# Late expert tiles, gathers, outer products and step order rearranged in a two-layer kernel on one core

**Profile.** How to read it: one execution, slowest core, us unless ns; L and a number is a source line. 1 busy time by engine, 2 the same in 40 slices (tenths; PEclk the granted TensorE clock), 3 DMA queues, 4 the chain that set the end, 5 groups by cost and what they waited for, 6 DMA issues and landing times.

```text
span 571.4 us, 9435 instructions
## 1 busy us (share of the span) xinstructions
PE 480.6 (84%) x2788; PEld 343.7 (60%) x2788; DVE 400.0 (70%) x1127; ACT 266.3 (47%) x635; POOL 302.1 (53%) x286
## 2 busy tenths in 40 slices
PE   1899999899999999999943537888989898888974
PEld 1899999788888989999722203233433443434333
DVE  5998686215678789788874741987767686877772
ACT  0335653566565665676411333644545454525100
POOL 6000005655565666573006779698989889654200
PEclk9999999899999999999978577897979899979985
DMA  8992001184645753633162210001010101000000
GB/s 183 249 286 75 1 1 32 34 230 131 143 131 181 213 172 111 202 48 55 48 192 58 55 48 7 0 10 46 10 46 11 46 14 43 0 18 1 18 18 20
DMA packets 58224, 45.54 MB, mean 80 GB/s; under 512 B 9664, under 2 KB 54464, under 8 KB 58176
## 3 DMA queue, kind: packets, MB, share of 16 engines
q1 hardware_dynamic: 51504, 33.41, 20.5%
q0 software_dynamic: 4608, 9.45, 7.6%
q10 hardware_dynamic: 2064, 2.10, 1.1%
HBM read 35.30 MB, written 9.63 MB: 79 GB/s over the span
## 4 chain that ended last, share of the span: by engine, by line
PE 68%; POOL 9%; DVE 7%; ACT 6%; issue 5%; DMA 3%; SPq 1%; ACTq 0%; POOLq 0%; DVEq 0%
PE psum L706 12%; PE psum L695 12%; PE psum L789 10%; POOL w_sb L478 6%; PE psum L558 4%; PE psum L793 4%; PE psum L559 4%; PE psum L609 2%; PE psum L660 2%; PE psum L771 2%; PE psum L682 2%; ACT mid L1008 2%; DMA toep<-impulse_responses 2%; PE psum L809 2%; PE psum L813 1%
## 5 line engine op out<-in xcount | busy, mean ns | idle before, releaser
L445 POOL DMA_INDIRECT xt<-rows,source x64 | 63.1, 987 | 121.0 <-DVE source L1222 69.9
L478 POOL DMA_INDIRECT w_sb<-slots_out,pos x64 | 70.2, 1098 | 46.5 <-DMA slots_out<-xt 27.9
L706 PEld LDWEIGHTS psum<-w_sb,mid 128*128 128x128 f32 x640 | 77.6, 192 | 2.0
L695 PE MATMUL psum<-xT,mid 128*128 128x256 f32 x320 | 77.5, 386 | 1.1 <-ACT mid L931 0.6
L706 PE MATMUL psum<-w_sb,mid 128*128 x640 | 77.7, 275 | 0.0
L1378 DVE TENSOR_TENSOR toep<-psum,xn_all 128x1024 f32<-128x1024 f32 x32 | 38.2, 1214 | 49.5 <-PE psum L789 30.0
L931 ACT ACTIVATE mid<-psum,b_sb 128x256 f32<-128x256 f32 x160 | 63.2, 478 | 5.5 <-PE psum L695 1.6
L695 PEld LDWEIGHTS psum<-xT,mid 128*128 128x128 f32 x320 | 58.8, 194 | 8.2 <-issue 1.7
L558 PE MATMUL psum<-big 128*128 128x128 f32 (+5 forms) x224 | 46.0, 288 | 12.9 <-POOL big L403 11.9
L559 PE MATMUL psum<-big 128*128 128x128 f32 (+2 forms) x224 | 44.5, 281 | 0.0
L558 PEld LDWEIGHTS psum<-big 128*128 128x128 f32 x224 | 35.5, 199 | 13.1 <-POOL big L399 11.8
(11 more groups left out here) (211 smaller groups left out, 1030.1 us busy)
## 6 DMA issues: line engine op xcount, KB each, us to landing
big<-impulse_responses SPq DMA_DIRECT2D x4, 2048.0 KB, 10.6
toep<-impulse_responses SPq DMA_DIRECT2D x3, 2048.0 KB, 11.1
w_sb<-in_w SPq DMA_DIRECT2D x8, 512.0 KB, 8.8
slots_out<-xt SPq DMA_DIRECT2D x7, 512.0 KB, 3.8
x_all<-in_x SPq DMA_DIRECT2D x4, 512.0 KB, 6.4
rows<-xn_all SPq DMA_DIRECT2D x4, 512.0 KB, 6.0
toep<-impulse_responses ACTq DMA_DIRECT2D x1, 2048.0 KB, 9.2
out_x<-mid SPq DMA_DIRECT2D x8, 256.0 KB, 2.3
```

Source lines behind the costliest of these rows:

```text
L445: pool.indirect_dma_start(out=xt(j)[:, q, :], out_offset=None, in_=xn_dram.ap(), in_offset=bass.IndirectOffsetOnAxis(ap=source[:, MQ * j + ...
L478: pool.indirect_dma_start(out=dst[:, t, :], out_offset=None, in_=slots_out.ap(), in_offset=bass.IndirectOffsetOnAxis(ap=pos[:, k, t:t + 1] ...
L695: last = mm(bank[h][:, MW * c:MW * c + MW], w1s[:, j % 2, f:f + P], xT[:, j % 2, :], start=True, stop=True)
L706: last = mm(bank[2 + j % 2][:, P * q:P * q + P], hT[:, j % 2, c, P * q:P * q + P], w2_sb[:, bass.ds(e, 1), c, :].rearrange("p a d -> p (a ...
```

**Old kernel.**

| what | value |
|---|---|
| time, median of 3 runs | 573.21 us (572.64 to 574.22) |
| profiled execution, time | 573.15 us |
| its span | 571.4 us |
| busy: PE / DVE / POOL / ACT | 480.6 / 400.0 / 302.1 / 266.3 us |
| mean granted TensorE clock | 0.921 |

**Task.**

```python
xn = layernorm(x)
x = x + ssm(xn) + moe(xn)             # layer 0
xn = layernorm(x)
x = x + linear_attention(xn) + low_rank_ffn(xn)   # layer 1

def ssm(x):                            # linear recurrence per channel, state of 16
    xg = x * sigmoid(x @ Wg.T + bg)
    s = s @ A[d] + xg_t * Bp[d]; y = s . Cp[d] + Dp * xg_t
    return layernorm(y + xg) * gamma + beta

def moe(x):                            # 8 experts, top 2 of them per row
    out = gelu(x @ w1[e] + b1[e]) @ w2[e] + b2[e]
    expert_out = layernorm(x + out) * gamma[e] + beta[e]
    return sum_e gates[:, e] * expert_out

def linear_attention(x):               # 16 heads of 8; feature(a) = a + 1 if a > 0 else exp(a)
    Q, K, V = feature(x @ Wq), feature(x @ Wk), x @ Wv
    Z = 1 / (Q . cumsum(K) + 1e-6)
    return (Q @ causal_running_sum(K^T V)) * Z @ Wo + bo

def low_rank_ffn(x):
    return gelu(x @ U1 @ V1 + b1) @ U2 @ V2 + b2
```

**Patch.** The tiles from 28 on (`LATE`) are stored as one batch of four and four pairs. For tiles 28 to 37 DVE only subtracts the mean and multiplies by the inverse root (`normal_rows`); POOL then multiplies by the expert's gamma and adds beta (`scale`). Tiles 38 and 39 stay with DVE. Channel group 5 of the recurrence moves between the expert tiles, and the input copy of group 7 moves from DVE to ACT. In layer 1 POOL gathers two groups (16 gathers) before the first outer products instead of four (32), and one group in each of steps 0 to 5 instead of steps 1 to 4. `outer` calls of a step are no longer interrupted by `roots`. On DVE `read_out(g, 0..1)` and `feature` come first in a step. On PE `turned_rows(m)` comes before `running(n, 0..1)`, and `hidden_all(m)` before `combined(g)`.

```diff
+LATE = MTILES - 12
+LAST = MTILES - 2
-BATCHES = [(j, 4) for j in range(0, MTILES - 4, 4)] + [(MTILES - 4, 2), (MTILES - 2, 2)]
-CONV_AFTER = {7: 0, 11: 1, 15: 2, 20: 3, 25: 4}
+BATCHES = [(j, 4) for j in range(0, LATE + 4, 4)] + [(j, 2) for j in range(LATE + 4, MTILES, 2)]
+CONV_AFTER = {7: 0, 11: 1, 15: 2, 20: 3, 25: 4, 36: 5}
-BACK_AFTER = {9: 0, 13: 1, 17: 2, 22: 3, 27: 4}
+BACK_AFTER = {9: 0, 13: 1, 17: 2, 22: 3, 27: 4, 38: 5}
...
# SP
-                sp.wait_ge(s_st_ready, j + n)
+                if LATE <= j < LAST:
+                    sp.wait_ge(s_late_ready, j + n - LATE)
+                else:
+                    sp.wait_ge(s_st_ready, j + n if j < LATE else LATE + j + n - LAST)
...
# POOL
+            def scale(j):
+                e = pool.value_load(eid[0:1, j:j + 1], min_val=0, max_val=E - 1)
+                pool.wait_ge(s_e_ready, j - LATE + 1)
+                rows = xt(j)
+                chain.mark(pool.tensor_tensor(rows, rows, egam[:, bass.ds(e, 1), :].broadcast_to([P, MQ, D]), ALU.mult))
+                chain.wait()
+                pool.tensor_tensor(rows, rows, ebet[:, bass.ds(e, 1), :].broadcast_to([P, MQ, D]), ALU.add).then_inc(s_late_ready, 1)
             for j in range(MTILES):
                 if j + 4 < MTILES:
                     fetch(j + 4)
                 shift(j)
+                if j == LATE + 7:
+                    scale(LATE)
+                    scale(LATE + 1)
+                if j == LATE + 8:
+                    scale(LATE + 2)
+                    scale(LATE + 3)
+                if j == LATE + 10:
+                    scale(LATE + 4)
+                    scale(LATE + 5)
+            for j in range(LATE + 6, LAST):
+                scale(j)
...
-            for t in range(TILES // 2):
+            for t in range(2 * GT):
                 gather(t)
-            outer(0, 0)
-            outer(0, 1)
+            for q in range(GT):
+                outer(0, q)
             roots(1, 3 * GT)
-            outer(0, 2)
             base(2)
-            outer(0, 3)
+            for t in range(2 * GT, 3 * GT):
+                gather(t)
             for n in range(1, GROUPS):
                 m = n + 1
-                outer(n, 0)
-                outer(n, 1)
+                for q in range(GT):
+                    outer(n, q)
                 if m < GROUPS:
                     roots(m, 2 * GT if m + 2 < GROUPS else GT)
-                outer(n, 2)
-                outer(n, 3)
                 if m + 1 < GROUPS:
                     base(m + 1)
-                if n <= 4:
-                    for t in range(GT):
-                        gather(TILES // 2 + GT * (n - 1) + t)
+                if n <= 5:
+                    for t in range(GT * (n + 2), GT * (n + 3)):
+                        gather(t)
...
# PE
-            convolve(5)
+            convolve(6)
             pe.wait_ge(s_hid_ready, 2 * MTILES)
-            convolve(6, 0)
-            back(5)
-            convolve(7, 5)
+            convolve(7, 0)
+            back(6)
             pe.wait_ge(s_xT_ready, MTILES)
-            back(6, 4, 1)
-            back(7, 7, 2)
+            back(7, 4, 1)
...
                 if g >= 0:
                     running(g, 2)
                     running(g, 3)
+                if m < GROUPS:
+                    turned_rows(m)      # was the first line of projections(m)
                 if n < GROUPS:
                     running(n, 0)
                     running(n, 1)
...
                 if m < GROUPS:
                     low_rank(m)
+                    hidden_all(m)
                 if g >= 0:
                     combined(g)
                 if m < GROUPS:
-                    hidden_all(m)
                     back_rank(m)
...
# ACT
                 if j in CONV_AFTER:
                     convolved(CONV_AFTER[j])
+                    if CONV_AFTER[j] == 5:
+                        toeplitz(act, 7)
+                        copy(xc[1][:, :, :], xg_all[:, :, 7 * CHD:8 * CHD].rearrange("p t d -> p d t")).then_inc(s_xc_ready, 1)
...
# DVE, expert tiles
+            def normal_rows(j):
+                for q in range(MQ):
+                    i, rows = MQ * (j % 4) + q, xt(j)[:, q, :]
+                    last = v.tensor_scalar(rows, rows, mvm[:, i, 0:1], rsm[:, i:i + 1], ALU.subtract, ALU.mult)
+                last.then_inc(s_e_ready, 1)
...
-                if j > 3:
+                if j == LATE + 3:
+                    roots(LATE, 4)
+                elif LATE + 3 < j < LAST:
+                    if j < LATE + 6:
+                        normal_rows(2 * j - LATE - 8)
+                        normal_rows(2 * j - LATE - 7)
+                    if j % 2:
+                        roots(j - 1, 2)
+                        normal_rows(j - 1)
+                        normal_rows(j)
+                elif j < LAST and j > 3:
...
             roots(MTILES - 2, 2)
-            dve.wait_ge(s_ssm_done, 6)
-            channels(7, 1)
             scaled(MTILES - 2)
             scaled(MTILES - 1)
...
# DVE, a step of layer 1
-                    read_out(g, 0)
-                    read_out(g, 1)
+                read_out(g, 0)
+                read_out(g, 1)
+                if front:
+                    feature(n, 0)
+                    feature(n, 1)
                 if norm:
                     dve.wait_ge(s_base_ready, m - 1)
                     outputs(m, 0)
...
                 if g:
                     weigh(g)
-                if front:
-                    feature(n, 0)
-                denominator(g)
-                if front:
-                    feature(n, 1)
-                guard(g)
                 if norm:
                     collected(m, ahead)
+                denominator(g)
+                if norm:
+                    spread_of(m, GT + GT * len(ahead))
+                guard(g)
+                fold(g, 0)
                 invert(g)
+                fold(g, 1)
                 if g:
                     delivered(g - 1)
-                if norm:
-                    spread_of(m, GT + GT * len(ahead))
-                if g:
-                    read_out(g, 0)
-                    read_out(g, 1)
-                fold(g, 0)
-                fold(g, 1)
                 read_out(g, 2)
                 read_out(g, 3)
```

More of the change, by code:

```diff
@@ L115, in two_layer_kernel @@
         hT = mid[:, 0:2048].rearrange("p (s c t) -> p s c t", s=2, c=FC)
-        conv = [mid[:, i:i + 1024].rearrange("p (k t) -> p k t", k=CHD // 4) for i in (3072, 0, 1024)]
+        conv = [mid[:, i:i + 1024].rearrange("p (k t) -> p k t", k=CHD // 4) for i in (3072, 0)]
         w1s = mid[:, 2048:3072].rearrange("p (s f) -> p s f", s=2)
@@ L260, in two_layer_kernel @@
         s_st_ready = sem("st_ready")
+        s_e_ready = sem("e_ready")
+        s_late_ready = sem("late_ready")
         s_ssm_done = sem("ssm_done")
@@ L823, in projections @@
             def projections(n):
-                turned_rows(n)
                 pe.wait_ge(s_n_T, n + 1)
@@ L828, in projections @@
                     projected(n, q)
+            turned_rows(0)
             projections(0)
@@ L899, in convolved @@
                 act.wait_ge(s_ssm_done, g + 1)
-                if 0 < g < 6:
+                if 0 < g < 7:
                     act.wait_ge(s_back_done, g)
@@ L951, in _ @@
                     convolved(CONV_AFTER[j])
+                    if CONV_AFTER[j] == 5:
+                        toeplitz(act, 7)
+                        copy(xc[1][:, :, :], xg_all[:, :, 7 * CHD:8 * CHD].rearrange("p t d -> p d t")).then_inc(s_xc_ready, 1)
                 if j in BACK_AFTER:
                     recurred(BACK_AFTER[j])
-            convolved(5)
-            toeplitz(act, 7)
+            convolved(6)
             act.wait_ge(s_o_done, MTILES)
[L958 to L962, removed]
+            convolved(7, 0, 1)
+            recurred(6)
+            recurred(7, 4)
             def evicted(n, q):
@@ L1331, in _ @@
                         scaled(j - 4)
-                    elif j < MTILES - 1:
+                    else:
                         scaled(j - 4)
[L1334 to L1340, removed]
+                        if j == LATE + 2:
+                            scaled(j - 3)
+                if j in BACK_AFTER and BACK_AFTER[j] < 5:
                     g = BACK_AFTER[j]
```

**Effect.** Change in run time: +4.0%.

| | before | changed |
|---|---|---|
| time, median of 4 runs | 573.72 us | 596.72 us |
| ratio, 95% interval | | 1.0401 (1.0369 to 1.0432) |
| profiled execution, time | 573.15 us | 597.99 us |
| its span | 571.4 us | 596.3 us |
| mean granted TensorE clock | 0.921 | 0.894 |

What follows compares the result with a forecast made beforehand. The prediction took DVE's late scaling, then the features, to limit the start, and nearly full POOL and PE to hold the steady step. It summed 573.2 - 13 + 3 = 563 us, with a range of 554 to 572 us.

Steps and rivals of the forecast that it cites:

- The late expert tiles: Last expert tiles: halving DVE's late scaling ends the tail sooner, first gather 6 us earlier, near 296 instead of 302.4 us.
- The first outer products: Start of layer 1: with 16 gathers first, features become the limit; another 14 us gained, 20 us earlier together.
- 13 us were to remain at the second step: Second step: 20 us gained, 12 us paid back in gathers, 5 us of POOL waiting gone, so 13 us remain.
- paid back by gathers: Gathers moved into the steps: 1.5 us each, 12 us a group; group 2's stand before the outer products of group 1.
- The steady step: Steady step of layer 1: keeps its length of 28.2 us, since POOL and PE are both nearly full.
- At the end 3 us: End of kernel: transposes ahead of two running sums of 5 us give back about 3 us net of the hidden copy.
- The strongest way to end slower: Six steps: late gathers and PE standing at transposes add 2.7 us each, about 576 us; slower overall had chance 0.10.

**Why the prediction was wrong.**

The forecast was 563 us with a range of 554 to 572 us, faster. Measured were 596.72 us against 573.72 us before, slower by 4.0% (3.7 to 4.3%).

**The cause of the outcome.** DVE's features and output adds, which read two operands from SBUF, are held up while POOL runs an outer product, some of them for its whole length. POOL's new order (gathers one group later, four products in a block, the roots behind them) lets the second feature and the first four output adds of a group begin just as the products do. They then take 5.6 and 5.5 us instead of 0.7 and 1.1 us, the statistics come late, POOL waits up to 6.3 us in each step for them, and the next group's transposes wait in turn. Two runs show it. With the products replaced by memsets of nearly the same duration (2.27 against 2.45 us), which only write, in the same order and with the same waits, the changed kernel took 558.65 us, 38.1 us less, while the same replacement in the kernel before saved 6.0 us. With POOL's layer-1 order alone put back as it was, the changed kernel took 569.85 us, 26.9 us less and 1.1% below the kernel before (ratio 0.9891).

A lower TensorE clock is not the cause. The mean granted clock did fall, from 0.921 to 0.894, but the steps differ at the same clock too: a step of the kernel before took 28.2 us at 0.88, one of the changed kernel 32.1 us at 0.87. What the clock's further fall adds (0.81 in the step of 32.6 us) was not separated.

The Trainium skill, page "SBUF — State Buffer", section "Who interferes with whom", says that a DVE instruction with two SBUF inputs contends with a GpSimd instruction that reads SBUF, but not with one that only writes it. These runs agree: the adds took 1.0 us in the mean in the changed kernel and 0.34 us with its products replaced by memsets. Applied to the change beforehand, the rule would have asked which DVE instructions fall under the products.

**Point by point.**

- *The late expert tiles were to bring the first gather 6 us forward.* It came at 303.95 us instead of 302.41 us. With this part alone the kernel took 574.80 us, ratio 0.9999. By the trace, POOL's work of 0.72 us a piece, the scaling among it, stretches DVE as well: links of DVE's chain of roots beside it took 0.65 to 0.67 us instead of 0.16. PE stood 4.4 us for one residual, and the loop, with one convolution more, ended 12 us later. That used up what DVE's shorter tail brought; no run separates the stretch from the added convolution.
- *The first outer products were to start 20 us earlier.* They started 14.6 us earlier (328.70 instead of 343.30 us): the 6 us of the first gather are missing and 1.5 us more, but some 2 us came back, since the first product needs only the first of the two features. The mechanism was right: the features became the limit.
- *13 us were to remain at the second step.* The forecast let part of the 20 us be paid back by gathers ahead of the second step's products. The transposes of the third group came at 377.77 us instead of 379.27 us, so 1.5 us remained. With memsets in place of the products they came at 368.93 us, 8.8 us earlier. Of these, 1.4 us are an earlier first gather in that execution and about as much, by estimate, the shorter time of the memsets for eight products (0.18 us each); the rest, about half of what was missing, had gone into stretched instructions of the first steps.
- *The steady step was to keep its 28.2 us, because POOL and PE were both nearly full.* This is the step that failed: it grew to 32.6 us, and the five steps from the third to the eighth group's transposes, put at no change, cost 20.5 us (158.1 against 137.5 us). The sum counted POOL's work and PE's work, and took DVE's durations as if they did not depend on what POOL runs beside them. In a step of either kernel at nearly the same granted clock, PE's busy time stayed (25.2 and 24.7 us) and POOL's fell (24.9 to 22.4 us), while DVE's rose from 19.7 to 27.8 us.
- *At the end 3 us were to be given back, for transposes that now stand ahead of two running sums.* From the eighth group's transposes to the end the changed kernel took 5.9 us more (60.4 against 54.6 us). With memsets in both kernels the difference is 0.3 us, so this too is mostly stretch.
- *The terms without the stretch.* With memsets in both kernels the changed one was 10.3 us faster (558.65 against 568.96 us), where the forecast had 10. By the traces it gained 10.2 us up to the third group's transposes (forecast 13), 1.3 us in the five steps (forecast none) and lost 0.3 us at the end (forecast 3). The agreement of the sums is partly luck: the first gather came no earlier there either (302.51 against 302.75 us).
- *The strongest way to end slower was gathers that arrive just before use, and PE waiting at the transposes, at 2.7 us a step and 576 us in all.* The direction came true, the price and the cause did not. PE did wait there, up to 5.9 us a step, but as the last in a row: with the memsets the late gathers and the same PE order went with a step of 27.0 us. And with the old PE order put back in the changed kernel it took 607.23 us, 10.5 us more, so in that kernel the transposes ahead were no cost but a gain.

What no single part shows: the new DVE order in the kernel before gave 570.94 us, 0.6% faster; the old one in the changed kernel gave 601.20 us, since adds then waited for gathers and POOL for features. With the gathers alone put back early the changed kernel took 605.65 us, with the products alone split again around the roots 589.87 us. The loss sits in the interplay of the two halves of POOL's order with DVE's order. That early gathers alone made the changed kernel 9 us slower goes back to its beginning: its first products start at 341.80 instead of 328.70 us and the third group's transposes come 7.8 us later, while the five steps after them take the same time (157.9 against 158.1 us).

**What to carry to other kernels.**

Before reordering POOL's queue, list the DVE instructions with two SBUF inputs, and see which POOL work they would run beside: four adds here took 1.1 us beside gathers and 5.5 us beside products. A stage that two engines nearly fill is not safe by its sum of busy times: which DVE instruction meets which POOL instruction sets durations too. In a ring of dependences (features, adds, statistics, roots, transposes) a stretched instruction lengthens every step: one feature and four adds grew here by 8.8 us together (5.11 and 5.52 us instead of 0.69 and 1.11), and the step was 5.6 us longer than with memsets (32.6 against 27.0 us).

**What the runs showed of the hardware.**

- The stretch does not go by an instruction's size, and not only by two inputs. In the kernel before with only DVE's order changed, adding a constant in place to 128 x 64 values, with one input, took 4.43 us: it began under the first of two products and ended with the second. In the changed kernel, where POOL was quiet, it took 0.16 us.
- The read-outs, with one input in PSUM, and the reductions kept their times: read-outs 1.21 us before and 1.22 us after, reductions 1.21 and 1.20 us.
- Two products back to back left DVE hardly a gap: one feature lasted 5.60 us beside two products of 4.84 us together. Short adds slipped in one at a time: of four, two took 0.34 us and two 2.53 us or more, the length of one product each.
